# A four-layer graph network: round three stores its sums by slot, and the second node pass fetches them by node

**Profiler page.** One profiled execution on the slowest core, in us unless ns is written; L12 is line 12 of the kernel. 1 busy time (PEld: TensorE's weight loads), 2 busy tenths in 40 slices (PEclk: granted clock), 3 DMA queues, 4 the chain that ended last, 5 costly groups with the idle time before them and its releaser, 6 DMA issues. The chain is left out here.

```text
span 6255.8 us, 85634 instructions
## 1 busy us (share of the span) xinstructions
PE 4133.4 (66%) x17854; PEld 2728.7 (44%) x17854; DVE 4512.4 (72%) x15647; ACT 2886.4 (46%) x7039; POOL 4319.2 (69%) x3928
## 2 busy tenths in 40 slices
PE   5569776435888866575322258788487777587876
PEld 3347454224666644364211135555254444243443
DVE  8868776875766767697433358888688888587776
ACT  1246365432333326465222258888444444344443
POOL 3767364665777767576888857666777777577775
PEclk8789997557999988798655579989755555688786
DMA  2543346985444438565666658888644444233332
GB/s 72 148 84 67 62 134 142 315 308 122 136 137 133 135 86 242 168 173 150 163 147 139 140 188 338 327 311 327 251 135 140 135 134 126 74 110 106 109 108 64
DMA packets 762286, 998.88 MB, mean 160 GB/s; under 512 B 353701, under 2 KB 561775, under 8 KB 749436
## 3 DMA queue, kind: packets, MB, share of 16 engines
q1 hardware_dynamic: 581916, 647.65, 32.6%
q0 software_dynamic: 180064, 348.06, 20.3%
HBM read 571.34 MB, written 480.27 MB: 168 GB/s over the span
## 5 line engine op out<-in xcount | busy, mean ns | idle before, releaser
L1601 PE MATMUL l_acc<-l_x,l_same 128*128 128x256 f32 x1200 | 411.2, 503 | 583.3 <-DMA l_x<-h_rows,l_at 487.0
L1601 PEld LDWEIGHTS l_acc<-l_x,l_same 128*128 128x128 f32 x1200 | 290.5, 254 | 679.5 <-issue 266.3
L1526 POOL DMA_INDIRECT l_x<-h_rows,l_at x400 | 443.5, 1109 | 131.6 <-issue 118.3
L760 PE MATMUL so_rank<-so_hot,ltri 128*128 128x256 bf16 x800 | 269.2, 336 | 336.7 <-DVE so_hot L658 331.1
L2015 PE MATMUL n_prod<-wg,n_xT 128*128 128x264 f32 x1568 | 489.1, 438 | 0.0
L1912 POOL TENSOR_SCALAR n_h<-n_rec 128x1024 f32<-128x1024 f32 x98 | 271.2, 2768 | 269.9 <-ACT n_rec L1954 269.8
L1536 POOL DMA_INDIRECT a_rows<-l_h,l_at_last x200 | 321.5, 1608 | 60.9 <-issue 59.7
L1689 DVE SCALAR_TENSOR_TENSOR l_square<-l_total 128x256 f32<-128x256 f32 x600 | 219.6, 421 | 191.4 <-ACT l_total L1647 191.4
L1647 ACT ACTIVATE l_total<-l_acc 128x1024 f32<-128x1024 f32 x150 | 153.1, 1021 | 437.9 <-PE l_acc L1601 437.2
L788 POOL DMA_INDIRECT s_sorted<-so_rows,so_at x200 | 204.6, 1023 | 192.3 <-DVE so_at L719 130.8
L2015 PEld LDWEIGHTS n_prod<-wg,n_xT 128*128 128x128 f32 x1568 | 284.4, 202 | 84.2 <-issue 8.5
(11 more groups left out here) (449 smaller groups left out, 14374.4 us busy)
## 6 DMA issues: line engine op xcount, KB each, us to landing
x_rows<-n_rec SPq DMA_DIRECT2D x98, 1056.0 KB
h_rows<-l_h SPq DMA_DIRECT2D x100, 512.0 KB
l_old<-h_rows SPq DMA_DIRECT2D x100, 512.0 KB
n_x<-x_in SPq DMA_DIRECT2D x98, 512.0 KB, 5.4
a_rows<-n_y SPq DMA_DIRECT2D x98, 512.0 KB, 5.1
n_x<-a_rows SPq DMA_DIRECT2D x98, 512.0 KB
x_rows<-n_x SPq DMA_DIRECT2D x98, 512.0 KB
out<-n_y SPq DMA_DIRECT2D x98, 512.0 KB
```

The costliest lines, as they stand in the source:

```text
L760: pe.matmul(out, c.ltri[:, :], sh.hot2[:, t.slot(2) * K4 + k, :], start=True, stop=False)
L1526: pool.indirect_dma_start(x[:, u, k, :], None, table[:, :], bass.IndirectOffsetOnAxis(ap=at[:, u, k:k + 1], axis=0), bounds_check=rows - 1 ...
L1601: last = pe.matmul(acc[:, t.slot(accs), k, :], same[:, t.slot(4), k, :], x[:, t.slot(4), k, :], start=True, stop=True)
```

**Starting point.**

- median of 3 runs: 6241.22 us (6239.69 to 6245.32)
- the profiled execution: 6257.55 us, span 6255.8 us
- busy over the span: PE 4133.4, DVE 4512.4, ACT 2886.4, POOL 4319.2 us

**Computes.**

```python
# layer L1, here with x of 50,000 nodes, vals = edge_weight, row = src, col = dst
for _ in range(3):
    h = segment_sum(vals[:, None] * h[col], row, num_segments=n_nodes)
    h = h / maximum(sqrt(sum(h * h, axis=-1)), 1e-12)
    acc = acc + h
x = layernorm(x + acc / 4)
# layer L2, the part that the node pass computes: a node's edge to itself alone
out = relu(h_own + bias)                      # h_own = x @ W
out = out / maximum(norm(out), 1e-12)
x = layernorm(x + out)
```

**Patch.** Round three writes its results by slot into `sum_dram` with a plain DMA store of the sync engine, as rounds one and two do; the accumulating scatter and its indices go. The table of each node's last edge, which round one already computes, is also written to DRAM and read back during round two as `node_place`, laid out as the node groups are. The second node pass fetches for each node the row of `sum_dram` at its place (an index out of bounds fetches nothing) and DVE adds it to the row of `a_dram`, times a flag that says whether the node has one. In the same pass the rectifier moves from GpSimd to ACT, with the scale in the same operation; the squares move from ACT to DVE; the weighted sum becomes one plain addition; the small operations on `value` take another form; the output rows are split 1 DVE, 2 ACT, 1 GpSimd instead of 2 and 2; stages lag by one more.

```diff
--- before.py
+++ after.py
...
+        dve.tensor_copy(self.place[:, :, :], upto[:, :, :]).then_inc(s("places"), 1)
...
+    result = (c.h1_dram, c.h2_dram, c.sum_dram)[n - 1]
...
-            def scatter(t):
-                u = t.slot(4)
-                pool.wait_ge(s("at_last"), t.g + 1)
-                pool.wait_ge(s("h_done"), t.g + 1)
-                pool.sem_inc(s("issuing"), 1)
-                for k in range(K4):
-                    pool.indirect_dma_start(c.a_dram[:, :], bass.IndirectOffsetOnAxis(ap=at_last[:, u, k:k + 1], axis=0),
-                                            h[:, u, k, :], None, bounds_check=N - 1, oob_is_err=False,
-                                            compute_op=ALU.add).then_inc(sent[u], 16)
             if n == 3:
...
             pool.sem_inc(s("issuing"), 1)
             for b in range(2):
-                if n < 3:
-                    pool.indirect_dma_start((c.h1_dram, c.h2_dram)[n - 1][:, :],
-                                            bass.IndirectOffsetOnAxis(ap=c.whole_slot[:, b:b + 1], axis=0),
-                                            whole_h[:, b, :], None, bounds_check=EP - 1, oob_is_err=False)\
-                        .then_inc(s("whole_sent"), 16)
-                else:
-                    pool.indirect_dma_start(c.a_dram[:, :], bass.IndirectOffsetOnAxis(ap=c.whole_node[:, b:b + 1], axis=0),
-                                            whole_h[:, b, :], None, bounds_check=N - 1, oob_is_err=False,
-                                            compute_op=ALU.add).then_inc(s("whole_sent"), 16)
+                pool.indirect_dma_start(result[:, :], bass.IndirectOffsetOnAxis(ap=c.whole_slot[:, b:b + 1], axis=0),
+                                        whole_h[:, b, :], None, bounds_check=EP - 1, oob_is_err=False).then_inc(s("whole_sent"), 16)
...
             def store(t):
-                sp.wait_ge(s("h_own"), t.g + 1)
-                sp.dma_start(edge_rows((c.h1_dram, c.h2_dram)[n - 1], t.g), h[:, t.slot(4), :, :]).then_inc(sent[t.slot(4)], 16)
+                sp.wait_ge(s("h_done" if n == 3 else "h_own"), t.g + 1)
+                sp.dma_start(edge_rows(result, t.g), h[:, t.slot(4), :, :]).then_inc(sent[t.slot(4)], 16)
...
+            if n == 1:
+                sp.wait_ge(s("places"), 1)
+                sp.dma_start(c.place_dram.rearrange("(h p l) -> p h l", h=2, p=P), counter.place[:, :, :]).then_inc(s("placed_all"), 16)
+                sp.wait_ge(s("placed_all"), 16)
             for u in range(4):
                 sp.wait_ge(ended[u], len(range(u, GROUPS, 4)) * 16)
...
+                    act.wait_ge(sent[v], t.turn(4) * 16)
                 for k in range(K4):
                     last = act.activation(h[:, v, k, :], total[:, v, k, :], ACT.Copy, scale=rn[:, u, k:k + 1])
                 last.then_inc(s("h_own"), 1)
+            if n == 2:
+                act.dma_start(c.node_place[:, 0:NG - 1, :], c.place_dram[0:(NG - 1) * ROWS].rearrange("(g p k) -> p g k", p=P, k=K4))\
+                   .then_inc(s("node_places"), 16)
+                act.dma_start(c.node_place[:, NG - 1, :], c.place_dram[N - ROWS:N].rearrange("(p k) -> p k", k=K4))\
+                   .then_inc(s("node_places"), 16)
...
         raw = sb("raw", [P, 2, 3, K4, 2])
         value, log, root = sb("value", [P, 2, 4, K4]), sb("log", [P, 4, K4]), sb("root", [P, 4, 4, K4])
         off, deviation, work = sb("off", [P, 2, 2, K4]), sb("deviation", [P, 4, K4]), sb("work", [P, 4, K4])
+        guard = sb("guard", [P, 4, K4])
         turn = c.ps("n2_turn", [P, 4, 512], ctx=ctx)
         prod = c.ps("n2_prod", [P, 4, 512], ctx=ctx)
...
-        TO_NORM, TO_B = 7, 9
+        TO_NORM, TO_B = 6, 9
...
-                    sp.wait_ge(s("x2"), t.g - 3)
+                    sp.wait_ge(s("summed"), t.g - 3)
...
-                dve.tensor_scalar(value[:, u, 0:2, :], raw[:, u, 0:2, :, 1], LN_EPS, None, ALU.add)
-                dve.tensor_scalar(value[:, u, AGAIN, :], raw[:, u, B, :, 1], 1.0 + LN_EPS, LN_EPS ** 2, ALU.mult, ALU.add)
-                have(dve, "squared", t.g - TO_NORM)
-                dve.tensor_scalar(value[:, u, NORM, :], raw[:, u, NORM, :, 1], NORM_EPS2, None, ALU.max).then_inc(s("values"), 1)
+                dve.scalar_tensor_tensor(out=value[:, u, 0:2, :], in0=raw[:, u, 0:2, :, 1], scalar=1.0, in1=guard[:, 0:2, :],
+                                         op0=ALU.mult, op1=ALU.add)
+                dve.scalar_tensor_tensor(out=value[:, u, AGAIN, :], in0=raw[:, u, B, :, 1], scalar=1.0 + LN_EPS, in1=guard[:, AGAIN, :],
+                                         op0=ALU.mult, op1=ALU.add)
+                have(dve, "squares", t.g - TO_NORM)
+                dve.scalar_tensor_tensor(out=value[:, u, NORM, :], in0=raw[:, u, NORM, :, 1], scalar=1.0, in1=guard[:, NORM, :],
+                                         op0=ALU.mult, op1=ALU.max).then_inc(s("values"), 1)
 
...
             def measure(t):
-                dve.wait_ge(loaded[t.slot(4)], 16 * (t.turn(4) + 1))
+                v = t.slot(4)
+                dve.wait_ge(loaded[v], 16 * (t.turn(4) + 1))
+                dve.wait_ge(got[v], 16 * K4 * (t.turn(4) + 1))
+                for k in range(K4):
+                    last = dve.scalar_tensor_tensor(out=more[:, v, k, :], in0=more[:, v, k, :],
+                                                    scalar=there[:, bass.ds(t.g * K4 + k, 1)], in1=x[:, v, k, :],
+                                                    op0=ALU.mult, op1=ALU.add)
+                last.then_inc(s("summed"), 1)
+                dve.wait_ge(s("summed"), t.g + 1)
                 if not t.early(1):
                     dve.wait_ge(s("a_var"), t.g)
                 dve.sem_inc(s("held"), 1)
-                statistics(t, x[:, t.slot(4)], stats_a, A, "a", 0)
+                statistics(t, more[:, v], stats_a, A, "a", 0)
+
+            def squares(t):
+
+                u = t.slot(2)
+                dve.wait_ge(s("prod_read"), 2 * t.g + 2)
+                dve.wait_ge(s("values"), t.g + TO_NORM - 1)
+                if not t.early(1):
+                    dve.wait_ge(s("squares"), t.g)
+                dve.sem_inc(s("held"), 1)
+                for k in range(K4):
+                    own = rec[:, t.slot(8), k, HALF:HALF + D]
+                    last = dve.scalar_tensor_tensor(out=square[:, k, :], in0=own, scalar=0.0, in1=own, op0=ALU.max, op1=ALU.mult,
+                                                    accum_out=raw[:, u, NORM, k, 1:2])
+                last.then_inc(s("squares"), 1)
 
             def sum_up(t):
                 v = t.slot(4)
-                dve.wait_ge(s("newton"), 3 * (t.g + TO_NORM) + 3)
+                dve.wait_ge(s("relu"), t.g + 1)
                 if not t.early(4):
                     dve.wait_ge(sent3[v], 16 * t.turn(4))
                     dve.wait_ge(s("y_done"), t.g - 3)
-                for k in range(K4):
-                    last = dve.scalar_tensor_tensor(out=x3[:, v, k, :], in0=h[:, v, k, :],
-                                                    scalar=root[:, (t.off + TO_NORM) % 4, NORM, k:k + 1],
-                                                    in1=x2(t)[:, k, :], op0=ALU.mult, op1=ALU.add)
-                last.then_inc(s("z"), 1)
+                dve.tensor_tensor(x3[:, v, :, :], r[:, t.slot(2), :, :], x2(t), ALU.add).then_inc(s("z"), 1)
                 dve.wait_ge(s("z"), t.g + 1)
                 if not t.early(1):
                     dve.wait_ge(s("b_var"), t.g)
@@ -1892,30 +1899,42 @@
             def out(t):
                 q, v = t.off + TO_B, t.slot(4)
                 dve.wait_ge(s("shift"), t.g + TO_B + 1)
-                for k in range(2):
-                    last = dve.tensor_scalar(x3[:, v, k, :], x3[:, v, k, :], root[:, q % 4, B, k:k + 1], off[:, q % 2, B, k:k + 1],
-                                             ALU.mult, ALU.add)
-                last.then_inc(s("x3_dve"), 1)
-            dve.memset(raw[:, :, :, :, :], 1.0)
-            weave(dve, [roots(3, newton_roots), roots(2, values), stage(10, sum_up), stage(12, out), stage(1, measure)])
+                dve.tensor_scalar(x3[:, v, 0, :], x3[:, v, 0, :], root[:, q % 4, B, 0:1], off[:, q % 2, B, 0:1],
+                                  ALU.mult, ALU.add).then_inc(s("x3_dve"), 1)
+            dve.memset(raw[:, :, :, :, :], 1.0).then_inc(s("begun"), 1)
+            for row, least in ((A, LN_EPS), (B, LN_EPS), (NORM, NORM_EPS2), (AGAIN, LN_EPS ** 2)):
+                dve.memset(guard[:, row, :], least).then_inc(s("begun"), 1)
+            dve.wait_ge(s("begun"), 5)
+            dve.tensor_scalar(there[:, :], c.node_place[:, :, :].rearrange("p g k -> p (g k)"), EP, None, ALU.is_lt).then_inc(s("there"), 1)
+            dve.wait_ge(s("there"), 1)
+            weave(dve, [roots(4, newton_roots), roots(3, values), stage(11, sum_up), stage(8, squares), stage(2, measure), stage(13, out)])
...
         @block.gpsimd
         def _(pool):
-            def positive(t):
-                u = t.slot(4)
```

(118 more changed lines are left out.)

12 lines of the change are left out of this document (5 added, 7 removed).

**Effect.** The kernel now needs 1.1% less time.

The changed kernel takes 6172.9 us (median of 4 runs, 6157.53 to 6181.4) against 6241.9 us of the kernel before on the same chip (4 runs): a ratio of 0.9886, 95% interval 0.9866 to 0.9907. It is faster by about 69 us, where 226 us were forecast, and lies above the forecast range.

What follows compares the result with a forecast made beforehand. GpSimd was taken to bound round three before the change and the node pass after it, at about 9.6 us a group. 6241 - 373 + 147 + 5 = 6020 us; predicted 6015 us, range 5915 to 6110.

Steps and rivals of the forecast that it cites:

- The direction: Whole kernel: faster by over 0.2% given chance 0.95, within 0.2% 0.02, slower 0.03.
- the removed scatter: Round three: GpSimd sets the pace; the change removes 167 accumulating scatters, 267.2 us plus 50.9 us issue in a 560 us stretch.
- The size of round three: Round three: 50 groups fall from 13.66 to 6.2 us each, so the round ends 373 us sooner.
- the 5.4 us of round one: Round three priced from round one's 5.4 us a group with the same gathers; two loads of old rows raise it to 6.2.
- the bound of the node pass: Second node pass: GpSimd becomes the bound at about 9.6 us a group, up from 8.2, adding 98 x 1.4 = 137 us.
- the longer pipeline: Second node pass: some 10 us more on top of the 137 us.
- The prediction's warning: Second node pass: gathers land late, DVE's longer chain takes 12.5 us a group, 420 us more; kernel near 6290; slower: chance 0.03.
- the saving on three small operations: Second node pass, DVE: operations of 0.81, 0.75 and 0.69 us should cost nearer 0.2 us in the other form.
- the weighted sum: Second node pass: DVE loses about 0.9 us of it a group, within its forecast total of 7.7 us.
- The table of places: Writing and reading it costs a few microseconds, 5 us in the sum.

**Why the prediction was right and where it failed.**

**The direction and the removed scatter were right.** In the kernel before, GpSimd set the pace of round three with eight indirect DMAs a group. With the scatter replaced by a plain store, round three went from 691.6 to 395.5 us. With that part alone, and the old node pass, the kernel took 5950.23 us (one run), so the whole 296 us reach the end of the kernel. That the kernel gets faster was right, 6241.9 to 6172.9 us, but by 69 and not 226 us.

**The size of round three was 77 us too large.** The prediction said 13.66 us a group before and 6.2 after, 373 us. 13.66 is right for the middle of the round (13.57 us over 30 groups), but not for all 50 groups: the last scatters run without gathers, and from the first to the last scatter it is 12.9 us a group. After, it is 6.80 us from the first to the last store, because the limit moved from GpSimd to the DMA engines, whose share of busy time rose from 0.63 to 0.89. Groups by line of the changed round three, 2980 to 3260 us:

```profile
L1521 POOL DMA_INDIRECT l_x<-h_rows,l_at x159 | 173.9, 1093 | 105.5 <-ACT l_at L1614 62.4 <-issue 40.5 <-PE l_acc L1583 2.6
...
L1662 DVE TENSOR_SCALAR l_same<-l_keys,s_key,s_w 128x128 f32<-128x128 f32 x156 | 44.6, 359 | 76.9 <-DMA l_keys<-s_keys 75.2 <-PE l_acc L1583 1.7
```

Even the small load of keys is waited for, 75.2 us in 280. With one of the two loads of old rows taken out, the stores came 5.82 us apart, and round three took 344.8 us. The prediction carried over the 5.4 us of round one, which loads no old rows, and gave those loads only 0.8 us.

**The step that failed most is the bound of the node pass.** The prediction let GpSimd become the limit at about 9.6 us a group, with DVE at 7.7 below it, and got 137 us and 10 for the longer pipeline. Measured are 253 us, and the limit is DVE: a group takes 10.88 us in the middle of the pass, 10.35 averaged over all of it, against 8.27 and 7.90 before. With all gathers left out, GpSimd was busy for 166 instead of 368 of 500 us, and the average stayed at 10.27 us. With the additions made twice, DVE had 1.55 us more work a group, and the group in the middle became 1.50 us longer. GpSimd itself needs 9.1 us (383.04 us in 48 groups, 7.98 each, and 1.1 of issue), less than the 9.4 forecast. This is the main cause of the measured outcome: DVE took up the squares and the additions and was full already, so the node pass gave back 253 of the 296 us.

The prediction's warning, gathers that land late and DVE with a longer chain at 12.5 us a group, names the right engine, but the landing plays no part: no DMA stands among DVE's waits, and without the gathers the pace is the same.

Two readings of the profile led to it. First, a busy time of 6.8 in 8.2 us a group was taken for slack. It was none: the idle rest, 1.44 us a group, consisted of waits for DVE's own results, about 0.2 us each, and of one stop of 4.4 us in eight groups at DVE's own branch, which no other engine ended. Nor did ACT set the pace, though it was busy 6.96 us a group and DVE 6.83: ACT waited for DVE (64.0 us in 500), DVE for nobody. 7.7 us of busy time (the prediction's own terms give 7.7 to 8.3) would have meant a group of about 9.1 us. Second, the saving on three small operations was taken from their mean durations, 0.81, 0.75 and 0.69 us. They overlap. The timeline of the kernel before (start, length):

```profile
4014.20 2.76 POOL L1912 TENSOR_SCALAR n_h<-n_rec 128x1024 f32<-128x1024 f32 x1 [2.53 <-ACT n_rec L1954]
...
4016.07 0.92 DVE L1849 TENSOR_SCALAR n_value<-n_raw 128x8 f32<-128x8 f32 x1
4016.16 0.84 DVE L1850 TENSOR_SCALAR n_value<-n_raw 128x4 f32<-128x4 f32 x1
4016.23 0.78 DVE L1852 TENSOR_SCALAR n_value<-n_raw 128x4 f32<-128x4 f32 x1
4016.43 1.67 DVE L1882 SCALAR_TENSOR_TENSOR n_x<-n_h,n_root,n_rec 128x256 f32<-128x256 f32 x4
```

All three end together, 0.94 us after the first began, with GpSimd's rectifier (`n_h`), and the next operation has already started. By the time that DVE was busy with them, the three operations fell from 0.84 to 0.54 us a group, and not by about 1.6 us. The same holds for the weighted sum: its four operations of 525 ns take 1.69 us together, the one that replaces them 1.23, and its first one overlapped with the three. Sum and small operations together gave back 0.26 us where about 2.5 were counted. In truth DVE gained 1.60 us (additions) and 1.48 us (squares), and lost 0.26 and 0.32 (one output row); its busy time a group grew by 2.56 us, from 6.83 to 9.39, and the group by 2.61.

**Which part of the change cost what.** With the rearrangement alone, no gathers and no additions, a group took 9.27 us on average: 1.37 more than before, and that kernel was slower than the one before by 1.24%. With the gathers, but no additions, it took 9.55, and with both 10.35. In this order more than half of the 2.45 us comes with the move of rectifier, squares and output rows. But 0.56 us of that are stops before the sum into x3, more than half of them until its store had landed, and the changed kernel no longer has them; of the 2.56 us of work that DVE gained, the move is 0.95 and the additions with their gathers 1.61. The gathers and additions with the old arrangement were not run. By an estimate, GpSimd would then have had 5.55 us of old work and 5.55 us for the gathers (202.0 + 53.1 us in 46 groups), about 11.1 us a group and more than the 10.88 measured; so some move was needed.

**The small terms.** The forecast of 6015 us lies 5 us below the prediction's own sum, 6020. The table of places cost about 2 us over rounds one and two (5 forecast). Not foreseen, and in our favour: the message layer, whose instructions are unchanged, ended 32.4 us earlier. This is luck for the number: without it the forecast would have been missed by more. It went with the new node pass and not with round three: with the new round alone it ended at 2308.5 us, as before (2307.9), and in all six kernels with the new node pass between 2262.6 and 2275.5 us. In the message layer DVE waited 116.8 us for its scatters (which do not accumulate) to land before, and 77.1 us with the new node pass alone, over the same 630 us. Why the code of a later stage changes this stays open; no run here tells.

**The port between DVE and GpSimd.** In the kernel before, DVE's three small operations were held up by GpSimd. In 54 of 61 groups they started while the rectifier ran on GpSimd, lasted 0.47 to 1.01 us, and ended 24 to 46 ns after it, every time. In the other 7 groups GpSimd had nothing running, and they took 0.16 to 0.17 us:

```profile
3868.72 0.17 DVE L1849 TENSOR_SCALAR n_value<-n_raw 128x8 f32<-128x8 f32 x1
```

It goes the other way too: one GpSimd operation on y (`n_y`) took 0.55 us by itself and 0.86 to 1.43 us where it ran beside DVE's weighted sum. In the changed kernel the three take 218, 173 and 327 ns on average; whether their new form or the rectifier's move did it, no run separates. With the additions left out of the changed kernel, one small operation of DVE, of 50 in the stretch, lasted 2.14 us while GpSimd ran its 2.16 us of n_y. The two starts and ends match:

```profile
3704.18 2.14 DVE L1824 SCALAR_TENSOR_TENSOR n_off<-n_raw,n_root 128x8 f32<-128x8 f32 x1 [0.19 <-DVE n_root L1814]
```

The Trainium skill, page "SBUF — State Buffer", section "Terms", says that DVE and GpSimd share one pair of ports, which one of them holds for a whole instruction while the other is fully blocked. The traces agree for the operations named here. They do not for all: other small operations of DVE took 0.17 us while the same rectifier ran, and the 49 others of the last kind at most 0.56 us.

**What to carry to other kernels.**

Before work is moved to an engine, look at what ends its idle time, and not only at its busy share: an engine whose idle time is ended by nobody but itself is full at 83%, also beside one that is busier but waits for it. Take a group's work and its time from the same stretch, in the middle of a stage, and mind that the ends of the stage run at another pace. Take durations of short neighbouring operations from the timeline, not from their means, because they overlap. And when the slowest part of a stage is removed, price the next limit from a stage with the same transfers, above all where loads run beside it.

**What the runs showed that was not expected.**

An accumulating indirect scatter held GpSimd for 1.57 us (median), one that does not accumulate (message layer) for 1.00, a gather for 1.01; as a plain store of the sync engine the same 512 KB cost no compute engine anything. A late store can hold a pipeline with four slots: in the rearranged pass DVE waited up to 1.1 us for the landing of x3. A branch back at the end of a loop of eight groups stopped DVE for 2.4 to 5.4 us, and in each such stop one packet of the instruction queue came in. And a stage's time moved by 32 us, up to 45 in other runs, with no change in its own instructions.
